# Interleaving the two softmax phases of an attention group on TensorE

**Profiler page.** One profiled execution on the slowest core, in us unless ns is written; L12 is line 12 of the kernel. 1 busy time (PEld: TensorE's weight loads), 2 busy tenths in 40 slices (PEclk: granted clock), 3 DMA queues, 4 the chain that ended last, 5 costly groups with the idle time before them and its releaser, 6 DMA issues.

```text
span 11490.5 us, 75265 instructions; the slowest of 8 cores (11405.7 to 11490.5 us)
## 1 busy us (share of the span) xinstructions
PE 7040.7 (61%) x24128; PEld 2308.6 (20%) x24128; DVE 2553.6 (22%) x2884; ACT 1618.7 (14%) x2905; POOL 248.3 (2%) x283
## 2 busy tenths in 40 slices
PE   1477777855566666666667667676888013888800
PEld 1233333321111111111111111112333001333300
DVE  3211111122222222222222222220000445000144
ACT  2100000011111111111111111110000222111111
POOL 0011111000000000000000000000000000000000
PEclk7678888965555555555555555557999555999855
DMA  2211111210000000000000000003111222111133
GB/s 89 57 33 35 39 38 39 54 70 6 21 4 4 4 19 3 3 3 3 3 3 2 3 3 2 3 3 102 46 46 42 110 110 92 44 45 45 36 146 135
DMA packets 118364, 443.52 MB, mean 39 GB/s; under 512 B 13665, under 2 KB 87521, under 8 KB 88033
## 3 DMA queue, kind: packets, MB, share of 16 engines
q0 software_dynamic: 16912, 119.74, 5.7%
q10 hardware_dynamic: 12962, 176.18, 3.9%
q1 hardware_dynamic: 88128, 142.78, 3.4%
HBM read 415.78 MB, written 142.61 MB: 49 GB/s over the span
## 4 chain that ended last, share of the span: by engine, by line
PE 60%; DVE 17%; DMA 10%; issue 6%; ACT 5%; another core or an unknown queue 1%; POOL 1%; DVEq 0%; ACTq 0%; POOLq 0%; SPq 0%
PE PB L540 5%; DVE stats L494 4%; PE PA L486 4%; PE PB L355 4%; PE PA L355 4%; DVE recT_sb L587 4%; DMA wq_sb<-wqkv 3%; PE PE L533 3%; PE PF L533 3%; PE PB L816 3%; PE PA L816 3%; PE PB L654 3%; PE PA L654 3%; DVE stats L225 2%; DMA x_t<-xin 2%
## 5 line engine op out<-in xcount | busy, mean ns | idle before, releaser
L587 DVE RECIPROCAL recT_sb<-PB 1x512 f32<-1x512 f32 x128 | 428.3, 3346 | 2536.7 <-PE PB L540 2536.7
L486 PE MATMUL PA<-k_sb,q_sb 128*128 128x512 bf16 (+3 forms) x1280 | 587.6, 541 | 640.3 <-DVE stats L494 432.8
L494 DVE TENSOR_REDUCE stats<-PA 128x1 f32<-128x1024 f32 (+7 forms) x512 | 506.0, 988 | 780.0 <-PE PA L486 780.0
L540 PE MATMUL PB<-ptb,ones_bf 128*1 128x512 bf16 (+3 forms) x1280 | 665.6, 520 | 0.0
L509 PE MATMUL PA<-ident,nmx_bf 128*1 128x128 bf16 x512 | 135.5, 265 | 835.8 <-DVE nmx_bf L506 835.8
L355 PE MATMUL PB<-arena,wq_sb 128*128 128x512 bf16 x2048 | 493.0, 406 | 126.4 <-DMA wq_sb<-wqkv 126.4
L355 PE MATMUL PA<-arena,wq_sb 128*128 128x512 bf16 x2048 | 492.8, 406 | 112.7 <-DMA wq_sb<-wqkv 112.7
L590 PE MATMUL PB<-recT_sb,ones_f 1*128 1x512 f32 x256 | 261.3, 1122 | 460.6 <-DVE recT_sb L587 460.6
L28 ACT CAST nmxT_sb<-PA 1x128 bf16<-1x128 f32 x512 | 130.6, 255 | 2012.6 <-PE PA L509 2012.6
L533 PE MATMUL PE<-ptb,vtm 128*128 128x512 bf16 (+3 forms) x640 | 346.9, 542 | 0.0
L533 PE MATMUL PF<-ptb,vtm 128*128 128x512 bf16 (+3 forms) x640 | 346.9, 542 | 0.0
(11 more groups left out here) (186 smaller groups left out, 7506.7 us busy)
## 6 DMA issues: line engine op xcount, KB each, us to landing
x_t<-xin ACTq DMA_DIRECT2D x32, 2048.0 KB, 9.1
wq_sb<-wqkv POOLq DMA_DIRECT2D x48, 1024.0 KB, 9.4
wslot<-wout POOLq DMA_DIRECT2D x32, 1024.0 KB, 17.1
x2s<-ln2tmp SPq DMA_DIRECT2D x16, 2048.0 KB, 6.3
wslot<-wffn POOLq DMA_DIRECT2D x32, 1024.0 KB, 16.5
x_t<-x2s ACTq DMA_DIRECT2D x16, 2048.0 KB
out<-y_t SPq DMA_DIRECT2D x16, 2048.0 KB, 9.8
Qs<-qout_sb SPq DMA_DIRECT2D x128, 128.0 KB, 7.5
```

The costliest lines, as they stand in the source:

```text
L486: off=off, qp=qp: e.matmul(PA[:, k0 - off: k0 - off + n], q_sb[qp][:, hg * 512 + qtl * 128: hg * 512 + (qtl + 1) * 128], k_sb[:, H * S + k ...
L494: vm = do("vector", lambda e, wd=wd, cix=cix: e.reduce_max(stats[:, cix:cix + 1], PA[:, 0:wd], axis=AX.X, negate=True), inc="sV", waits=(( ...
L540: e.matmul(sums_ap[0:1, j0 * 128: j0 * 128 + cw], ones_bf1[:, 0:1], ptb[pb][:, j0 * 128: j0 * 128 + cw], start=(kc == 0), stop=(kc == nkc ...
L587: vrc = do("vector", lambda e, gp=gp: e.reciprocal(recT_sb[gp][0:1, :], sums_ap[0:1, 0:512]), inc="sV", waits=(("sT", pe_grp),))
```

**Starting point.**

- time, median of 2 runs: 11511.95 us (11420.77 to 11603.13)
- time of the profiled execution: 11492.01 us
- its span (slowest core): 11490.5 us
- TensorE busy: 7040.7 us (61%)
- VectorE busy: 2553.6 us (22%)
- ScalarE busy: 1618.7 us (14%)
- chain that ended last: TensorE 60%, VectorE 17%, DMA 10%, issue 6%, ScalarE 5%
- granted clock, mean of the slowest core: 0.650

**Task.**

```python
q = _apply_rope(q, cos, sin); k = _apply_rope(k, cos, sin)
scores = jnp.einsum('bqhgd,bkhd->bhgqk', qg, k) * scale
scores = jnp.where(causal[None, None, None, :, :], scores, -1e+30)
probs = jax.nn.softmax(scores, axis=-1)
out = jnp.einsum('bhgqk,bkhd->bqhgd', probs, v)
```

**Patch.** A phase-1 step becomes a function of its query tile. Phase 2 becomes a list of items, one for each key chunk and one for the tail. With `ni` items of the previous group, `ni * (qi + 1) // 5` of them have been issued before step `qi`; the rest, the tail among them, come after the fourth step. The instructions inside a step and inside an item are as before.

```diff
-            for qtl in range(4):
+
+            def mk_ph1(qtl, tb=tb, hg=hg, H=H, gp=gp, qp=qp):
                 qt = tb * 4 + qtl
...
                 nmx_evs.append(ev)
+
+            prev_items = pend_ph2[0] or []
+            ni = len(prev_items)
+            pi = 0
+            for qi in range(4):
+                take = (ni * (qi + 1)) // 5 - pi
+                for f in prev_items[pi:pi + take]:
+                    f()
+                pi += take
+                mk_ph1(qi)
+            for f in prev_items[pi:]:
+                f()
             nmx_ready = nmx_evs[-1]
...
-                for kc in range(nkc):
+                def kc_item(kc):
...
-                while pend_pv:
-                    emit_pv(*pend_pv.pop(0))
-                pe_grp = cnt("sT")
...
+                def tail_item():
+                    while pend_pv:
+                        emit_pv(*pend_pv.pop(0))
+                    pe_grp = cnt("sT")
...
+                for kc in range(nkc):
+                    items.append(lambda kc=kc: kc_item(kc))
+                items.append(tail_item)
+                return items
+
+            pend_ph2[0] = mk_ph2()
+        if pend_ph2[0]:
+            for f in pend_ph2[0]:
+                f()
             pend_ph2[0] = None
```

More of the change, by code:

```diff
@@ L526, in mk_ph2 @@
                 pend_pv = []
+                items = []
                 def emit_pv(kc, pb, j0, cw):
@@ L616, in build_program @@
-        if pend_ph2[0] is not None:
-            pend_ph2[0]()
+                def tail_item():
+                    while pend_pv:
+                        emit_pv(*pend_pv.pop(0))
+                    pe_grp = cnt("sT")
+                    vrc = do("vector", lambda e, gp=gp: e.reciprocal(
+                        recT_sb[gp][0:1, :], sums_ap[0:1, 0:512]), inc="sV",
+                        waits=(("sT", pe_grp),))
+                    do("tensor", lambda e, gp=gp: e.matmul(
+                        sums_ap[:, 0:512], ones_f[:, :], recT_sb[gp][0:1, :],
+                        start=True, stop=True), inc="sT", waits=(("sV", vrc),))
+                    pe_bc = cnt("sT")
+                    bc = do("scalar", lambda e, gp=gp: CP(e, bcast_sb[gp][:, :],
+                                                          sums_ap[:, 0:512]),
+                            inc="sA", waits=(("sT", pe_bc), ("sV", bcast_used[gp])))
+                    bc_last[0] = bc
+                    wev = (("sA", bc),)
+                    if aspill[sp]:
+                        wev = wev + (("sQA%d" % sp, aspill[sp]),)
+                    ve = do("vector", lambda e, sp=sp, gp=gp, a=pvb["ap"]: e.tensor_mul(
+                        astg[sp][:, :], a[:, 0:512], bcast_sb[gp][:, :]),
+                        inc="sV", waits=wev)
+                    pvb["free"] = ve
+                    bcast_used[gp] = ve
+                    do("sync", lambda e, sp=sp, hg=hg, tb=tb: e.dma_start(
+                        out=As[:, hg * S + tb * 512: hg * S + (tb + 1) * 512],
+                        in_=astg[sp][:, :]),
+                       inc="sQA%d" % sp, n=16, waits=(("sV", ve),))
+                    aspill[sp] += 16
+                    nmxT_used[gp] = pe_grp
```

**Estimate beforehand.** The prediction took TensorE, at a granted clock of 0.50, to bound the kernel in attention. Savings of 184 us (row copy) and 86 us (VectorE queue) summed to 270 us, giving 11240 us, range 11130 to 11370.

**Effect.** The edit saved 2.6% of the run time.

| | before | after |
|---|---|---|
| median of all runs | 11562.67 us (10 runs) | 11281.05 us (12 runs) |
| lowest to highest | 11420.77 to 11860.53 us | 11123.19 to 11467.16 us |
| ratio after / before | | 0.9736, 95% interval 0.9663 to 0.9809 |
| span of the profiled execution, slowest core | 11490.5 us | 11121.6 us |
| TensorE busy | 7040.7 us (61%) | 6949.1 us (62%) |

The change makes the kernel 2.6% faster. The interval is clear of no change, but it reaches down to a gain of 1.9%. The ratio is taken from undisturbed runs alone; the medians also hold runs in which one die had a lower granted clock for part of the time.

What follows compares the result with a forecast made beforehand.

Steps and rivals of the forecast that it cites:

- a removed gap comes off the end one for one: In attention, where TensorE bounds the kernel, a microsecond of gap removed is a microsecond off the end.
- The row copy: Score matmuls waiting for ScalarE's copy of the transposed row: 372 waits of 0.49 us go, 184 us.
- The queue on VectorE: A group's first reduction no longer queues behind the previous group's output multiply: 86 us in all.
- What was predicted to stay: TensorE's 0.50 clock, the transposing matmul's wait of about 1.69 us, and the reciprocal wait of 3.6 us a group.
- The sum of 270 us: Total gain in attention from two gaps: 184 us at the row copy and 86 us at the VectorE queue.
- the first term: Score matmuls' wait for ScalarE's copy of the transposed row: 372 x 0.49 = 184 us saved.
- The rival of the prediction: Exps beside reductions lengthen 512 transposing-matmul waits by 0.3 us each, giving back 150 us, leaving 11390 us; within 2%: 0.3.

**Why the prediction was right, and which term was too small.**

**The main cause.** The kernel became 2.6% faster because two idle gaps of TensorE at the edges of the max steps (the four phase-1 steps of a group) were filled with matmuls of the previous group, while TensorE, with its waits, sets the pace of attention. One gap is the wait for ScalarE's copy of the row of maxima, between the steps; the other is the queue on VectorE ahead of a group's first reduction. The attention stretch of a core, from the first transposing matmul to the last output multiply, fell from 5362.8 to 5057.3 us, 305.5 us. With items (pieces of the previous group's second phase) put between the steps alone it fell by 200.6 us, with items ahead of the first step alone by 98.8 us.

**That a removed gap comes off the end one for one.** This was the premise, and it held, if anything with something on top: 268.9 us of waits went, and 305.5 us of time. The wait of the transposing matmul, which the change left at 777 us, went down to 97 us when items were also put ahead of that matmul; 59 us of waits came up elsewhere, and the stretch fell by another 736 us.

**The row copy: predicted 184 us.** TensorE's waits for ScalarE's copy of the transposed row went from 191.6 to 5.9 us, 185.7 us. The twelve that are left belong to the first group of each block, which has nothing to put in between.

**The queue on VectorE: predicted 86 us.** The first reduction of a group no longer stands behind the previous group's output multiply. It shows in the two waits behind that reduction: 835.8 to 776.7 us for the transposing matmul and 432.8 to 408.7 us for the second score half, 83.2 us together. With items ahead of the first step alone these two waits came out the same (777.2 and 406.9 us), and with items between the steps alone they stayed as they were (834.1 and 435.0 us).

**What was predicted to stay, stayed.** The granted clock in attention was 0.50 before and 0.50 to 0.51 after, in stretches of 2000 us on core 5. The transposing matmul is issued right behind the scores that it depends on, so no interleaving of whole steps can hide its wait; the wait for the reciprocal was 460.6 us before and after. This is why so large a reordering moves the time by 2.6% only: of about 1,920 us of waits in attention (835.8 + 460.6 + 432.8 + 191.6) it takes away 269.

**What was mis-sized.** The sum of 270 us missed some 36 of the 305.5 us. Its terms counted idle time alone, and a gap costs more than that: a matmul that is followed at once lets the next begin before it ends (below, one of 0.27 us is followed after 0.20). Rows of the kernel before:

```profile
6513.50 0.27 PE L509 MATMUL PA<-ident,nmx_bf 128*1 128x128 bf16 x1 [1.71 <-DVE nmx_bf L506]
...
6514.26 1.01 PE L486 MATMUL PA<-k_sb,q_sb 128*128 128x512 bf16 x2 [0.49 <-ACT nmxT_sb L28]
...
6532.18 0.27 PE L509 MATMUL PA<-ident,nmx_bf 128*1 128x128 bf16 x1 [2.10 <-DVE nmx_bf L506]
...
6532.53 0.59 PE L558 MATMUL PC<-q_sb,k_sb 128*128 128x512 bf16 x1
```

And of the kernel after:

```profile
6542.85 0.27 PE L510 MATMUL PA<-ident,nmx_bf 128*1 128x128 bf16 x1 [1.71 <-DVE nmx_bf L507]
...
6543.05 0.61 PE L572 MATMUL PC<-q_sb,k_sb 128*128 128x512 bf16 x1
```

The next score matmul started 0.76 us after a transposing matmul (6513.50 to 6514.26), of which 0.49 us was counted as wait. In the changed kernel an item starts 0.20 us after one (6542.85 to 6543.05), so a boundary between steps saves 0.56 us and not 0.49. Further, the first item used to start 0.35 us after the fourth transposing matmul (6532.18 to 6532.53); a later item stands there now, and its start takes about 0.20 us.

The times from one start to the next, added up over all 7,680 matmul records of attention on core 0, split the gain. From a transposing matmul to the matmul behind it, the sum fell from 338.1 to 111.2 us, by 226.9 us, where the row copy had been put at 184: the forecast was 43 us short here. From a score matmul to the matmul behind it, it fell from 1856.6 to 1781.9 us, by 74.7 us, where the queue on VectorE had been put at 86: 11 us too much. Everything else fell by 4 us. So the two errors partly cancelled. That overlap is what is missing from the first term rests on these records; no run changed the overlap by itself.

**The rival of the prediction.** Exps running beside the reductions were to lengthen each wait of the transposing matmul by 0.3 us. They did not. In the changed kernel they hardly meet: a group's next reduction starts only when its score matmuls are done, and the exp of the item ahead is over by then (in a last-block group one starts at 6537.00 and takes 0.60 us, and the reduction starts at 6538.98). Of 768 reductions on core 5, 62 have an exp beside them, and their times are the same with and without to 0.01 us (0.29 us for 128 columns, 0.42 us for 256). With the step cut in two, 62 of the reductions of 1024 columns do run beside an exp for part of their time, and take 1.22 to 1.23 us, as those alone do. One of them, on core 5:

```profile
3102.69 1.23 DVE L495 TENSOR_REDUCE stats<-PA 128x1 f32<-128x1024 f32 x1 [3.44 <-PE PA L487]
...
3103.16 0.28 ACT L597 ACTIVATE ptb<-PD 128x128 bf16<-128x128 f32 x1 [2.06 <-PE PD L588]
```

**The time.** 11240 us was forecast from a median of 11511.95 us, which is a ratio of 0.976; 0.974 was measured. The 36 us by which the sum was short are 0.3% of the time.

**What to carry to other kernels.**

Work put between two dependent steps hides only the waits at the place where it is put. Before reordering, list for each gap which instruction waits and what the instruction directly ahead of it is: here the gaps at the step boundaries held about 270 us, and the one inside the step 777 us, so the cut belonged inside the step: with the step cut there too, the kernel took 0.9115 of the time before, against 0.9736. One piece longer than the gap was enough: with one item ahead of each step (about 1.07 us of matmuls in the last block, for gaps of 0.49 us) the stretch was 5064.7 us, against 5057.3 us with up to four. And a gap cost more than its idle time here, by 36 us in 305.5.

**What was not expected of the hardware.**

The granted clock of TensorE stayed at the 1.2 GHz level through attention however full the engine was. Stretches of 2000 us in the middle of attention on core 5, of the kernel before and then of the one with the step cut in two (busy time of PE, PEld, DVE, ACT, POOL, then the granted clock, DMA share and GB/s):

```profile
4700.00:6700.00 2000.00, 1326.16 (x2852) 260.10 (x2851) 477.10 (x656) 330.54 (x677) 0.00 (x0) 0.50 0.01 3
```

```profile
4700.00:6700.00 2000.00, 1577.46 (x3470) 313.54 (x3469) 564.70 (x743) 403.11 (x817) 0.00 (x0) 0.50 0.01 3
```

TensorE was busy 66% of the time in one and 79% in the other, at 0.50 in both. In a stretch of 32 us of the kernel before it was busy for 31.74 us, at 0.50. Shortly after attention, in the output projection, 20 us of back-to-back matmuls of 128 x 128 by 512 columns had 0.94, near the 2.4 GHz level (kernel before):

```profile
7870.00:7890.00 20.00, 20.00 (x88) 8.85 (x87) 0.69 (x1) 0.59 (x1) 0.00 (x0) 0.94 0.11 29
```

The Trainium skill, page "TensorE: Matmul & The Clock Gate", section "What's actually happening", says that the throttled state is the default and that sustained activity releases it. The projection agrees (0.94); the stretch of attention with TensorE busy 31.74 of 32 us does not, if busy time is taken for activity. About half of its matmuls read one row (L568) or write one row (L540). What kept the clock down there was not tried and stays open.

The attention stretch hardly depends on how the core ran before it: with the step cut in two, core 0 began attention at 2366.8 us and core 5, in the same execution, at 2530.6 us, and the stretches were 4321.2 and 4320.7 us. All eight lie between 4313.1 and 4321.2 us.
